# Edge keys made inside the row attention, and the second expert bias added on GpSimd

## The edit

The seven key operations become a generator, `key_making`. Inside the attention's loop VectorE calls it twice per row: in every four rows eight steps make the keys of 288 columns, the eighth of them only a semaphore count. The fourteen passes of the loop make 4,032 columns; `compact_edges` makes the last 64. The products with ones go away: each 128x128 product of the second layer now starts its own accumulation, and GpSimd adds the bias, repeated over all partitions, to the finished rows in SBUF before they are stored. GpSimd adds the first nine units ahead of the reduction of the counts, and the others after its second reduction.

```diff
+EARLY_COLS, KEY_STEPS = 288, 8
+def key_making(nc, src, dst, tmp):
+
+    yield nc.vector.tensor_scalar(tmp, src, TOKENS - 1, NEAR >> NODE_BITS, ALU.is_lt, ALU.mult)
+    yield nc.vector.tensor_scalar(src, src, TOKENS - 1, None, ALU.min)
+    yield nc.vector.scalar_tensor_tensor(out=tmp, in0=tmp, scalar=VALID >> NODE_BITS, in1=dst, op0=ALU.add, op1=ALU.add)
+    yield nc.vector.tensor_scalar(tmp, tmp, NODE_BITS, None, ALU.logical_shift_left)
+    yield nc.vector.tensor_scalar(dst, dst, TOKENS, -1, ALU.is_lt, ALU.mult)
+    yield nc.vector.tensor_tensor(src, src, tmp, ALU.bitwise_or)
+    yield nc.vector.tensor_tensor(src, src, dst, ALU.bitwise_and)
@@ row_attention, vector @@
+            first, parts = 5, {}
+            def key(s, b):
+                if isinstance(s, int):
+                    return
+                if b == first and "steps" not in parts:
+                    v.wait_ge(e_in, 32)
+                    at = ds((s - b) * (EARLY_COLS // 4), EARLY_COLS)
+                    parts["steps"] = key_making(nc, SRC[:, at], DST[:, at], KT[:, :])
+                    parts["done"] = 0
+                v.wait_ge(key_step, (s - b) * (KEY_STEPS // 4) + (parts["done"] + AHEAD))
+                v.sem_inc(key_carried, 1)
+                parts["done"] += 1
+                if parts["done"] < KEY_STEPS:
+                    next(parts["steps"]).then_inc(key_step, 1)
+                else:
+                    v.sem_inc(key_step, 1)
                     nc.vector.reciprocal(RI[:, :], SM[:, b % 2, :]).then_inc(inv_made, 1)
+                key(s, b)
                 if real(s - 1):
...
                     nc.vector.tensor_copy(QK[:, :, :, :].rearrange("p w j k -> p (w j k)"), QKP[:, :]).then_inc(qk_out, 1)
+                key(s, b)
                 if real(s + 3):
@@ compact_edges, gpsimd @@
+            def biases(first, last):
+                pool.wait_ge(w_in, 16 * 4)
+                for m in range(first, last):
+                    g, e = m // EXPERTS0, m % EXPERTS0
+                    pool.wait_ge(y_out, m + 1)
+                    y = Y[:, g % 2, e, :].rearrange("p (k c) -> p k c", c=C)
+                    nc.gpsimd.tensor_tensor(y, y, B2[:, e * C:(e + 1) * C].unsqueeze(1).to_broadcast([P, GROUP, C]), ALU.add).then_inc(y_biased, 1)
+
+            biases(0, FIRST_COUNT + 2)
             pool.wait_ge(counted, 1)
...
             pool.partition_all_reduce(LOOSE_A[:, :], LOOSE_N[:, :], P, bass.bass_isa.ReduceOp.max).then_inc(loose_max, 1)
+            biases(FIRST_COUNT + 2, UNITS_X)
@@ compact_edges, tensor @@
-                for e in (m % EXPERTS0, m % EXPERTS0 + 1):
-                    row = slice(e * QUAD_ROWS, e * QUAD_ROWS + 1)
-                    nc.tensor.matmul(PY[e % NY][:, :], ones[row, :], B2[row, :], start=True, stop=False, skip_group_check=True)
...
-                                                start=False, stop=(k == GROUP - 1 and c == CHUNKS - 1), skip_group_check=True)
+                                                start=(c == 0), stop=(c == CHUNKS - 1))
@@ compact_edges, vector @@
-            link(nc.vector.tensor_scalar(TMP, SRC, TOKENS - 1, NEAR >> NODE_BITS, ALU.is_lt, ALU.mult))
...
-            link(nc.vector.tensor_tensor(SRC, SRC, DST, ALU.bitwise_and))
+            rest_of = slice((F - 8) // 4 * EARLY_COLS, ECOLS)
+            for step in key_making(nc, SRC[:, rest_of], DST[:, rest_of], TMP[:, rest_of]):
+                link(step)
```

More of the change, by code:

```diff
@@ L321, in _, with row_attention @@
             v.wait_ge(bias_added, NZ)
-def row_attention(nc, sem, A, X, BN, PB, MB, m_in, ident, mean, rstd, weights, prefetch, spare):
+def key_making(nc, src, dst, tmp):
[6 more added lines that the diff above has]
+    yield nc.vector.tensor_tensor(src, src, dst, ALU.bitwise_and)
+def row_attention(nc, sem, A, X, BN, PB, MB, m_in, ident, mean, rstd, weights, prefetch, spare, SRC, DST, e_in):
     with ExitStack() as ctx:
@@ L354, in row_attention @@
         out_done, x_added, carried = sem("out_done"), sem("x_added"), sem("att_carried")
+        KT = local("key_part", [P, EARLY_COLS], I32)
+        key_step, key_carried = sem("key_step"), sem("key_carried")
         block = ctx.enter_context(nc.Block())
@@ L418, in _ @@
             nc.vector.tensor_scalar(bg[:, :], bg[:, :], 0.5, None, ALU.mult).then_inc(bg_half, 1)
+            first, parts = 5, {}
[14 more added lines that the diff above has]
+                    v.sem_inc(key_step, 1)
+            v.sem_inc(key_step, AHEAD)
             def turn(s, b):
@@ L611, in compact_edges @@
         UNITS_X = GROUPS * EXPERTS0
+        FIRST_COUNT, PER_UNIT, STORE_BEHIND = 7, 8, 1
         HT, Y = local("ht", [P, SLOTS, CHUNKS, BANK]), local("y", [P, 2, EXPERTS0, BANK])
-        ones = local("ones", [P, P])
         PU = [ctx.enter_context(nc.psum_tensor(f"x0_pu{k}", [P, BANK], F32)) for k in range(NU)]
@@ L616, in compact_edges @@
         up_done, hidden, y_done, y_out = sem("x0_up"), sem("x0_hidden"), sem("x0_y"), sem("x0_y_out")
-        y_stored, ones_set = [sem(f"x0_y_stored{u}") for u in range(2)], sem("x0_ones")
+        y_stored, y_biased = [sem(f"x0_y_stored{u}") for u in range(2)], sem("x0_y_biased")
         block = ctx.enter_context(nc.Block())
@@ L649, in _ @@
         def _(pool):
-            pool.memset(ones[:, :], 1.0).then_inc(ones_set, 1)
             for q in range(QUARTERS):
@@ L721, in rows_out, with keep_rows @@
                 nc.scalar.activation(Y[:, g % 2, e, :], PY[m % NY][:, :], ACT.Copy).then_inc(y_out, 1)
[L722 to L727, removed]
+            def keep_rows(g):
+                act.wait_ge(y_biased, (g + 1) * EXPERTS0)
+                act.dma_start(Y_D[g], Y[:, g % 2, :, :].rearrange("p e n -> p (e n)")).then_inc(y_stored[g % 2], 16)
+            act.wait_ge(w_in, 16 * 4)
             for m in range(UNITS_X + LEAD):
@@ L741, in _ @@
                     rows_out(m - LEAD)
+                kept = m - LEAD - STORE_BEHIND
+                if kept >= 0 and kept % EXPERTS0 == EXPERTS0 - 1:
+                    keep_rows(kept // EXPERTS0)
+            keep_rows(GROUPS - 1)
             for u in range(2):
@@ L746, in _ @@
         def _(pe):
-            pe.wait_ge(w_in, 16 * 7)
-            pe.wait_ge(ones_set, 1)
+            pe.wait_ge(w_in, 16 * 4)
             def up(m):
@@ L758, in up @@
                         .then_inc(up_done, 1)
-            def biases(m):
-                after(pe, y_out, m + 1 - NY + 1)
-                for e in (m % EXPERTS0, m % EXPERTS0 + 1):
-                    row = slice(e * QUAD_ROWS, e * QUAD_ROWS + 1)
-                    nc.tensor.matmul(PY[e % NY][:, :], ones[row, :], B2[row, :], start=True, stop=False, skip_group_check=True)
             def down(m):
@@ L770, in down @@
                 pe.wait_ge(hidden, (m + 1) * CHUNKS)
+                after(pe, y_out, m - NY + 1)
                 for k in range(GROUP):
@@ L780, in _ @@
                 if m >= LEAD:
-                    if (m - LEAD) % 2 == 0:
-                        biases(m - LEAD)
                     down(m - LEAD)
@@ L1942, in load @@
         queue.dma_start(w2[:, :, :], W2.rearrange("e (k p) c -> p (e k) c", p=P)).then_inc(w_in, 16)
[L1943 to L1947, removed]
+        if repeated:
+            queue.dma_start(B2[:, :], b2.rearrange("e c -> (e c)").partition_broadcast(P)).then_inc(w_in, 16)
+        else:
+            for k in range(GROUP):
                 queue.dma_start(B2[k * QUAD_ROWS:k * QUAD_ROWS + experts, :], b2).then_inc(w_in, 16)
@@ L2700, in metaformer @@
                                          flat(SUMS)[:, 0:2 * BANK].rearrange("p (a b) -> p a b", a=2), PB, MB, MASK_D, m_in, X, BN, mean, rstd, ident, att_load)
-                        row_attention(nc, sem, c0, X, BN, PB, MB, m_in, ident, mean, rstd, att_weights, load_ahead, KC[:, 0:4 * HEADS * T])
+                        row_attention(nc, sem, c0, X, BN, PB, MB, m_in, ident, mean, rstd, att_weights, load_ahead, KC[:, 0:4 * HEADS * T], SRC, WORK.bitcast(I32), e_in)
                     with nc.cleanup_on_exit():
```

## What the kernel has to compute

```python
# row attention, one row at a time
logits = einsum('bsqhd,bskhd->bshqk', q, k) + mask_bias + pair_bias
x = x + (softmax(logits) @ v * sigmoid(gate)) @ w_o + b_o
# graph attention: src, dst = edge_index; softmax over the edges of each dst -> top-2 expert gates
# experts, all four on every token, weighted later by the gates
for ei in range(4):
    hh = gelu(x @ W1[ei] + b1[ei])                 # 128 -> 256
    out = out + g[..., None] * (hh @ W2[ei] + b2[ei])   # 256 -> 128
```

## The kernel as it stood

| what | value |
|---|---|
| median of three (lowest to highest) | 1709.23 us (1707.33 to 1712.07) |
| the profiled execution's own time | 1706.55 us |
| its span | 1704.8 us, granted TensorE clock 0.94 |
| busy share of the span | PE 87%, DVE 76%, ACT 50%, POOL 43% |
| row attention, 200 to 300 us, busy | PE 99.90, DVE 87.76, ACT 92.65, POOL 66.29 us |
| expert units and edge keys, 540 to 680 us, busy | PE 140, DVE 133.2, ACT 66.5, POOL 0 us |
| products with ones (L765), 380 to 760 us | 36.1 us busy, 128 records |
| attention's bias add on POOL (L396), 128x1024 f32 | 2375 ns each |

### One profiled run, no edit

One profiled execution on the slowest core, in us unless ns is written; L12 is line 12 of the kernel. 1 busy time (PEld: TensorE's weight loads), 2 busy tenths in 40 slices (PEclk: granted clock), 3 DMA queues, 4 the chain that ended last, 5 costly groups with the idle time before them and its releaser, 6 DMA issues. The chain is left out here.

```text
span 1704.8 us, 32719 instructions
## 1 busy us (share of the span) xinstructions
PE 1481.9 (87%) x11406; PEld 1061.4 (62%) x11406; DVE 1290.2 (76%) x2787; ACT 857.9 (50%) x2400; POOL 730.1 (43%) x707
## 2 busy tenths in 40 slices
PE   5699999997869999949898888995684996899998
PEld 3588888885536666636676777773233553477777
DVE  6788888886898999667799999887982345655444
ACT  5599999997584444411155444322532224633330
POOL 3666666663110000047777777775562003900000
PEclk9799999998989999969999989998896998899999
DMA  9300000000001111162111010112447411244534
GB/s 311 129 2 0 0 0 0 0 0 1 25 26 76 57 72 75 50 145 9 9 10 8 8 8 8 9 9 92 179 127 184 99 37 26 102 157 170 174 151 150
DMA packets 75961, 114.80 MB, mean 67 GB/s; under 512 B 17713, under 2 KB 61665, under 8 KB 66657
## 3 DMA queue, kind: packets, MB, share of 16 engines
q1 hardware_dynamic: 63024, 93.62, 16.8%
q0 software_dynamic: 9984, 3.21, 3.6%
q10 hardware_dynamic: 2864, 16.85, 2.4%
HBM read 83.13 MB, written 30.52 MB: 67 GB/s over the span
## 5 line engine op out<-in xcount | busy, mean ns | idle before, releaser
L1277 POOL DMA_INDIRECT sb_ge_gs<-source_rows,sb_ge_idx x288 | 294.5, 1023 | 87.8 <-issue 86.6
L1709 PE MATMUL acc<-sb_ge_b,sb_ge_ol 128*128 128x320 f32 x576 | 188.5, 464 | 19.4 <-DVE sb_ge_b L1489 19.4
L476 ACT ACTIVATE sb_KC<-sb_KC,sb_neg_max 128x128 f32<-128x128 f32 x512 | 197.4, 390 | 0.0
L396 POOL TENSOR_TENSOR sb_bias<-sb_PB,sb_TT 128x1024 f32<-128x1024 f32 x64 | 152.0, 2375 | 104.2 <-DVE sb_KC L434 104.2
L2215 ACT ACTIVATE sb_x_ht<-x_pu,sb_x_b 128x512 f32<-128x512 f32 x128 | 87.7, 687 | 123.8 <-PE x_pu L2225 123.8
L773 PEld LDWEIGHTS x_py<-sb_x_w,sb_ht 128*128 128x128 f32 x1024 | 122.0, 192 | 39.6 <-ACT sb_ht L713 22.0
L1709 PEld LDWEIGHTS acc<-sb_ge_b,sb_ge_ol 128*128 128x128 f32 x576 | 106.5, 200 | 54.4 <-DVE sb_ge_b L1489 22.5
L757 PE MATMUL x_pu<-sb_TT,sb_x_w 128*128 128x512 f32 x256 | 124.1, 609 | 16.4 <-ACT sb_ht L713 15.1
L2245 PEld LDWEIGHTS x_py<-sb_x_w,sb_x_ht 128*128 128x128 f32 x1024 | 124.5, 195 | 22.2 <-issue 17.5
L2245 PE MATMUL x_py<-sb_x_w,sb_x_ht 128*128 128x128 f32 x1024 | 128.8, 281 | 1.5 <-DVE sb_x_ht L2287 1.4
L1326 ACT ACTIVATE sb_ge_olt<-p_turned 128x512 f32<-128x512 f32 x72 | 42.9, 595 | 169.7 <-PE p_turned L1686 160.4
(11 more groups left out here) (440 smaller groups left out, 3512.7 us busy)
## 6 DMA issues: line engine op xcount, KB each, us to landing
sb_x_wide<-gate_rows SPq DMA_DIRECT2D x30, 1024.0 KB, 7.1
expert_rows<-sb_y ACTq DMA_DIRECT2D x16, 1024.0 KB, 3.9
sb_ce_y<-expert_rows SPq DMA_DIRECT2D x12, 1024.0 KB, 8.0
sb_ge_gs<-source_rows,sb_ge_idx POOLq DMA_INDIRECT x288, 2.4
sb_z_edges<-in_L_conv_z SPq DMA_DIRECT2D x4, 1024.0 KB, 9.0
sb_TT<-scaled_mask SPq DMA_DIRECT2D x4, 1024.0 KB, 10.4
sb_z_edges<-in_L_ffn_edge_index SPq DMA_DIRECT2D x2, 2048.0 KB, 10.3
sb_TT<-expert_rows SPq DMA_DIRECT2D x4, 1024.0 KB, 10.4
```

The costliest lines, as they stand in the source:

```text
L396: nc.gpsimd.tensor_tensor(BM[:, s % 2, :, :], PB[:, :, :], MB[:, s * T:(s + 1) * T].unsqueeze(1).to_broadcast([P, HEADS, T]), ALU.add).the ...
L476: last = nc.scalar.activation(PR[:, b % 2, h, :], LG[:, b % 2, at, :], ACT.Exp, bias=NM[:, b % 2, at:at + 1], accum_out=SM[:, b % 2, h:h + 1])
L1277: pool.indirect_dma_start(GS[:, j, k, :], None, SRC_T, bass.IndirectOffsetOnAxis(ap=IDX[:, j, k:k + 1], axis=0))\
L1709: last = nc.tensor.matmul(ACC[:, q, 0:WIN * PART], OL[:, j % 2, c * CHUNK + k, :], B[:, c, k, :, :].rearrange("p x w -> p (x w)"), start=F ...
```

## Measured

Change in run time: +0.64%.

The change made the kernel slower: 1722.48 us against 1709.78 us, a ratio of 1.0064 with a 95% interval of 1.0046 to 1.0083. The profiled execution took 1721.44 us, its span is 1719.7 us.

What follows compares the result with a forecast made beforehand. The prediction took TensorE to bound the attention, and VectorE's sorting and TensorE's products, ending almost together, the later stage. It summed 1709.2 - 14 (later stage) + 6 (attention) to 1701 us, between 1691 and 1713 us.

Steps and rivals of the forecast that it cites:

- the price of the key operations in the attention: Attention: 22.8 us of key work become some 28 us in 56 rows, about 0.5 us a row; 6 us reach TensorE.
- VectorE's 0.65 us of idle time: Attention: idle time in a row of 5.35 us takes most key work; 0.1 us per row reaches TensorE.
- VectorE as the possible new limit of the attention: Attention, strongest way to slower: 0.35 us more per row, 20 us over 56 rows, giving 1715 us; slower had chance 0.15.
- VectorE's search of the keys: Later stage: only 64 columns of keys remain, so the search ends 20.5 us earlier, near 504 instead of 524.4.
- waiting for the reduced counts: Later stage: counts' reduction moves behind two bias adds to near 510.5; VectorE waits 6.5 us, leaving 14 us of gain.
- TensorE's shorter stream: Later stage: without its products with ones, some 34 us, TensorE would end near 690 us and no longer count.
- GpSimd keeps up: Later stage: bias adds take about 1.2 us each against some 3.5 us of a unit on TensorE, so they keep up.

## Looking back

### Why the prediction was wrong

The prediction was 1701 us, with 1691 to 1713 us as its range; the kernel took 1722.48 us, against 1709.78 us before. The step that failed is the price of the key operations in the attention. The prediction put them at about 0.5 us a row, most of it within VectorE's 0.65 us of idle time, so that 6 us would reach the end. The attention took 27.7 us more.

- **The main cause is a conflict between VectorE and GpSimd over SBUF.** One of the two key steps of each row stood behind the reciprocal, in the middle of GpSimd's 2.38 us bias add. There it took 1.15 to 1.29 us, and in a row followed in the trace it ended 0.31 us after the add did; the steps at the other place, behind the copy of q and k, took 0.31 to 0.47 us. With both steps moved out of the bias add, and nothing else changed, none took over 0.52 us, the attention grew by 2.9 us instead of 27.7 us, and the kernel took 1699.62 us. One extra scratch operation behind the reciprocal in the kernel before took 1.29 us and lengthened the attention by 30.4 us with two SBUF inputs; with one input it took 0.40 us and lengthened it by 0.3 us. The Trainium skill says in "SBUF — State Buffer", section "Who interferes with whom", that VectorE and GpSimd share one pair of SBUF ports, which one instruction holds to its end. It counts VectorE's two-port modes, and two SBUF inputs against a GpSimd operation that reads SBUF, as users of the pair, and `tensor_reduce` on trn2 as no user; beside the bias add the runs agree, with 1.15 us for the `tensor_scalar` steps, 1.29 us for those with two inputs, and 0.40 us for the reduction. They don't agree everywhere: with the steps moved, 41 of them, by the profile's spans, ran inside GpSimd's 0.79 us normalizing operation, which reads SBUF too, and took their usual 0.29 to 0.52 us.

- **The wait closes a loop, so idle time could not absorb it.** After the change the logits operation of VectorE releases GpSimd's bias add 1.30 us after its own start; the add takes 2.38 us; the key step ends some 0.3 us behind it; and the operations from there to the next logits take about 2 us. That is 6.0 us, above the 5.35 us that TensorE needs. Measured rows took 5.87 us, and VectorE was busy for 98.62 of 100 us, wait included. With one waiting operation a row and less work (the extra one with two inputs) a row took 5.93 us, no less than with two key steps, which fits the loop and not the amount of work. The prediction compared busy time with idle time and never asked what GpSimd did at that moment. It did name VectorE as the possible new limit of the attention, at 1715 us with 20 us lost, but gave no cause for it; the loss was larger, and the work fitted once it was moved.

- **The key stage gave back what was forecast, half of it by luck.** The prediction had 14 us: VectorE's search of the keys 20.5 us earlier, less 6.5 us of waiting for the reduced counts. Up to the first gather of the next stage the gain was 27.7 - 13.4 = 14.3 us. VectorE's own stream ended only 7.5 us sooner in the stage. The search ended 21 us earlier in it, and the wait for the counts was 4.97 us. But VectorE lost 4.3 us where an operation of 0.18 us waited for GpSimd's memset (4.48 us), and some 4 us more later in the sort: 2.4 us in three of twelve copies of 0.17 us, which ran beside GpSimd's bias adds and took 0.68 to 1.11 us, and 1.6 us in the last six rounds, after the adds had ended, for a reason that stays open. The other 6.8 us came from the start of the next stage, which the prediction had left out. Before, VectorE waited 5.83 us there for GpSimd's first instruction; after, it waited 0.44 us in all at that point, none of it for GpSimd. The bias adds did that. Before, two MODIFY_POOL_CONFIG records stood in GpSimd's queue at the start of the next stage, ahead of its first ordinary instruction behind a reduction over the partitions, and this instruction began 7.1 us behind them. After, the records stand ahead of the first bias add behind the reduction, and the delay falls into a stretch in which VectorE doesn't wait for GpSimd. In the kernel with the steps moved, too, VectorE ended the key stage only 1.2 us sooner than before, and the first gather came 8.0 us sooner.

- **TensorE's shorter stream was worth 1 us.** Before, the last store of expert rows, which hangs on TensorE's stream, was issued at 724.26 us and took 3.8 us to land, 1.0 us behind VectorE's end, and the next stage began 1.2 us later, at 729.26 us. After, it began 1.2 us behind VectorE's end. The prediction had TensorE 34 us shorter; its stream got 20 us shorter within the stage, as the prediction's claim that GpSimd keeps up was too smooth. The adds behind the second reduction started late, and ScalarE waited 20.4 us once for them. That stayed without price because VectorE ended the stage 16 us after TensorE. With the bias adds on GpSimd but all keys made in the key stage, the kernel took 1709.54 us, ratio 1.0008 with an interval of 0.9995 to 1.0021. That doesn't make the adds free: VectorE ended the stage 7.8 us later than before, beside them, and the start of the next stage gave 6.4 us of it back.

So the cost was mis-sized by 22 us (27.7 instead of 6), from a conflict that the prediction left out. The gain had the forecast size, but about half of it came from a wait that the prediction hadn't counted.

### What to carry to other kernels

Before a VectorE operation is put into a gap, look at what GpSimd does in that gap: an operation on SBUF alone with two inputs, or a fast copy or scalar operation, may have to wait for the rest of GpSimd's running instruction, as it did here beside a 2.38 us add and not beside a 0.79 us operation, and the profile books that as busy time. Compare the duration of the same operation at two places, or its end with the end of GpSimd's instruction. Here the place alone decided between 1722.48 us and 1699.62 us.

### What the runs showed that I had not expected

VectorE's waits for GpSimd also appear beside a GpSimd instruction that only writes: a `tensor_scalar` on 128x40 ended at 540.89 us with a memset that ended at 540.85 us. And GpSimd's first instruction of the next stage came late before the change, so that VectorE waited for it. The rows before, and behind them two records of GpSimd's queue (count; shortest, median and longest in ns; first and last start in us):

```profile
736.51 0.23 POOL L1263 IOTA sb_ge_iota_i<- 128x128 int32 x1 [206.69 <-issue]
737.08 0.29 DVE L1401 CAST p_held<-sb_ge_iota_i 128x128 f32<-128x128 int32 x1 [5.83 <-POOL sb_ge_iota_i L1263]
```

```profile
L1263 POOLq MODIFY_POOL_CONFIG  x2: 11/11/11, 729.3 to 729.4; - x2
```

And after, where GpSimd had added biases until 732.75 us and the same two records stand at the bias adds:

```profile
748.48 0.24 POOL L1301 IOTA sb_ge_iota_i<- 128x128 int32 x1 [15.73 <-POOLq L2739]
750.89 0.30 DVE L1439 CAST p_held<-sb_ge_iota_i 128x128 f32<-128x128 int32 x1 [0.44 <-DVE sb_ge_b L1433]
```

```profile
L701 POOLq MODIFY_POOL_CONFIG  x2: 82/82/83, 545.9 to 545.9; - x2
```

VectorE's last operation of the stage before was at 727.04 and at 747.22 us, so this first instruction came 9.5 us behind it before and 1.3 us after. The 206.69 us without work are not the reason: in the key stage before, GpSimd stood still for 56.40 us and then began within 0.1 us of ScalarE's operation that released it. The late instruction goes with the two configuration records. They stand ahead of GpSimd's first ordinary instruction behind the second reduction over the partitions, at 729.4 us before, and the instruction began 7.1 us later, at 736.51 us; after the change they stand at 545.9 us, and the first bias add behind them began 7.5 us later, at 553.47 us. The first reduction has two such records as well, at 502.8 us before, and began 6.2 us later, at 509.02 us. In all six kernels the next stage's first GpSimd instruction was late, by some 7 us, where these records stood ahead of it, and prompt where a bias add had taken them.
